# A decoder layer's pair loop: key contraction behind its unit's products, value copy first in unit 1, first norm one unit up, x2's turn ahead of the output projection

## The chip, the cores and the metric

One core of one Trainium2 chip. The metric is the device time of one execution in microseconds (us). The engines are PE (TensorE: matmuls and transposes), DVE (VectorE), ACT (ScalarE), POOL (GpSimd) and SP (SyncE, which issues DMAs). Each works through its own queue in order and waits on semaphores; the queues are written out by hand.

## What is computed

A decoder layer on 16 sequences of 64 tokens with 512 features, in float32:

```python
x = layernorm(x + attention(x))            # 32 query heads, 8 key/value heads of 16, rope, causal
x = layernorm(x + linear_cross_attention(x, ctx))
x = layernorm(x + mixture_of_experts(x))   # 16 experts, top 4, and a shared expert
```

The cross-attention is linear and treats the 64 tokens as channels, the 512 features as positions: `q = softmax(Wq x)` over each head's 64 channels, `k = softmax(Wk ctx)` over the positions, `out = Wout (v k^T) q + b`, and a norm over the 64 channels of each position, scaled by `g`.

## The kernel before, in words

The kernel has two blocks. The first, the pair loop, takes the sequences two at a time (8 pairs of 128 rows) through attention, first norm, cross-attention, second norm and the router's scores. The second routes tokens, runs the experts and the last norm. The change is in the first block alone.

`walk` (L211) emits, on each engine, `attention(0)` and then iterations j = 0 to 9; j = 2 to 5 are a loop of the hardware, the others are written out. One iteration works on four pairs at different stages: attention of pair j+1 (`attend`, j up to 6), keys and queries of pair j (`keys`, j up to 7), the rest of the cross-attention of pair j-1 (`prev`, j from 1 to 8), the scores of pair j-2 (`older`, j from 2). It has eight units u = 0 to 7, and each engine's `iteration` says what it does in each unit, in order. Of each pair there are eight key tiles and eight query tiles (128x512). A key tile is one unit behind in its transposition (`k_tile`), a query tile two units late in its product and two more in its transposition (`q_tile`), so that units 0 and 1 of iteration j still work on query tiles of pair j-1 (`q_runs`).

In each unit PE turns a query tile (`q_turn`, L461), multiplies a key tile (`k_product`, L411), turns the previous key tile (`k_turn`, L422), and multiplies a query tile (`q_product`, L450). These four make 1.7 to 1.8 us. Around them each unit has one piece of something else:

- unit 0: `qkv(j+1)` (L310), then `gate(j-2)` (L490), the router's product;
- unit 1: `k_contract(j-1)` (L430) in front of the four, `turn_qk(j+1)` (L324) behind them. The contraction sums over positions from the turned keys `k_t` into `pf`. It waits for the score copy (`score_out`, ACT), which frees `pf`. The last transpose of `turn_qk` (L333) waits for the value copy (`values`, ACT);
- unit 2: `k_matrix(j-1)` (L442), which reads ACT's copy `kx` of the contraction, then `scores(j+1, 0)` (L336);
- units 3 to 7: the second scores, `final(j-1)`, transposes of the probabilities, `variance`, `weigh_values`, and in unit 7 `out_proj(j+1)` (L379), which waits for ACT's `o_out`, and then `turn_x2(j-1)` (L483), which turns the output of the second norm into `pf`.

ACT, unit 1: `q_tout` and `k_out` (copies of the turned tiles out of PSUM), `kx_out`, `values`, `k_exp`, `q_exp`, `split_x1(j, 0)`. `k_out` of a pair's first key tile overwrites `k_t` and so waits for the contraction of the pair before (L635). ACT, unit 0: `x2t_hi`, `q_tout`, `k_out`, `k_exp`, `q_exp`, `score_out`, `split_c(j, 1)`, `root1(j)`.

The first norm: DVE's `norm1_stats(j)` (L816) in unit 7 of the iteration before, then `root1(j)` (L597, two small activations) on ACT, then DVE's `norm1(j)` (L826) at the head of unit 1, which writes `xres`. From `xres` come `xs` in two halves: `split_x1(j, b)` on ACT (L611), the high part, and on POOL (L1017), the low part. `q_product(j, 0)` in unit 2 needs `xs`.

DVE, units 0 to 2, in order: `x2t_lo`, `q_total`, `k_sums`, `k_max`, `q_max`, `rotate(j+1)` (L774, its last add is L788); `norm1(j)`, `q_total`, `k_max`, `q_max`, `key_blocks(j+1)`; `q_total`, `k_max`, `q_max`, `m_out(j-1)`, `a_softmax(j+1, 0)` (its first reduction is L801). POOL, unit 1: `q_norm` (L991), then `split_x1(j, 0)`.

```python
def k_contract(j):                                   # PE, L430
    pe.wait_ge(s_kts, 8 * j + 8)                     # the pair's key tiles are copied out
    ...
        pe.wait_ge(s_score, j)                       # pf is free
def k_out(j, u):                                     # ACT, L630
    ...
            act.wait_ge(s_kx, j)                     # first tile of a pair: the contraction has read k_t
```

Of the kernel before, what the change touches and what calls it, by code (L numbers as in the profile page):

```python
# [55 lines left out]
def decoder_layer(nc, d):  # L56
    ctx = ExitStack()
    with ctx:
# [183 lines left out]
        with nc.Block() as block:  # L242
# [66 lines left out]
            def _(pe):  # L309
# [120 lines left out]
                def k_contract(j):  # L430

                    pe.wait_ge(s_kts, 8 * j + 8)
                    pe.wait_ge(s_ld_ct, 16 * (j + 1))
                    if due(j):
                        pe.wait_ge(s_score, j)
                    for t in range(4):
                        for b in range(2):
                            mm = pe.matmul(pf[64 * b:64 * b + 64, :], ctxt_st[:, t, 64 * b:64 * b + 64], k_t[:, b, t, :],  # L438
                                           start=(t == 0), stop=(t == 3))
                    mm.then_inc(s_kx, 1)  # L440
# [9 lines left out]
                def q_product(j, u):  # L450

                    b, nt = u // 4, u % 4
                    if nt == 0:
                        pe.wait_ge(s_x1l, 2 * j + b + 1)
                    if due(8 * j + u):
                        pe.wait_ge(s_qsub, 8 * j + u)
                    pe.matmul(px[:, 0:512], xs[:, b, 128 * nt:128 * nt + 128], xwq_h[:], start=True, stop=False)
                    pe.matmul(px[:, 0:512], xs[:, b, 128 * nt:128 * nt + 128], xwq_l[:], start=False,  # L458
                              stop=True).then_inc(s_qmm, 1)
# [40 lines left out]
                def iteration(j, attend, keys, prev, older):  # L500
                    for u in range(8):
                        qj, qu = q_tile(j, u, 0)
                        tj, tu = q_tile(j, u, 2)
                        if prev and u == 1:
                            k_contract(j - 1)
                        if q_runs(j, u, 2, keys, prev):
                            q_turn(tj, tu)
                        if keys:
                            k_product(j, u)
                        if k_runs(u, keys, prev):  # L510
                            k_turn(*k_tile(j, u))
                        if q_runs(j, u, 0, keys, prev):
                            q_product(qj, qu)
                        if prev and u == 5:
                            variance(j - 1)
                        if prev:
                            if u == 2:
                                k_matrix(j - 1)
                            if u == 4:
                                final(j - 1)  # L520
                        if attend:
                            if u == 0:
                                qkv(j + 1)
                            if u == 1:
                                turn_qk(j + 1)
                            if u == 2:
                                scores(j + 1, 0)
                            if u == 3:
                                scores(j + 1, 1)
                            if u == 4:  # L530
                                turn_prob(j + 1, 0)
                                turn_prob(j + 1, 1)
                            if u == 5:
                                turn_prob(j + 1, 2)
                                turn_prob(j + 1, 3)
                            if u == 6:
                                weigh_values(j + 1)
                            if u == 7:
                                out_proj(j + 1)
                        if prev:  # L540
                            if u == 7:
                                turn_x2(j - 1)
                        if older and u == 0:
                            gate(j - 2)

# [4 lines left out]
            def _(act):  # L550
# [161 lines left out]
                def iteration(j, attend, keys, prev, older):  # L712
                    for u in range(8):
                        qj, qu = q_tile(j, u, 0)
                        tj, tu = q_tile(j, u, 2)
                        if older and u == 0:
                            x2t_hi(j - 2)
                        if attend and u == 7:
                            o_out(j + 1)
                        if attend and u == 2:  # L720
                            q_out(j + 1)
                        if q_runs(j, u, 2, keys, prev):
                            q_tout(tj, tu)
                        if k_runs(u, keys, prev):
                            k_out(*k_tile(j, u))
                        if prev:
                            if u == 1:
                                kx_out(j - 1)
                            if u == 5:
                                root_o(j - 1)  # L730
                            if u == 6:
                                root2(j - 1)
                        if attend and u == 1:
                            values(j + 1)
                        if keys:
                            k_exp(j, u)
                        if q_runs(j, u, 0, keys, prev):
                            q_exp(qj, qu)
                        if attend == 2 and u == 7:
                            split_x(j + 2)  # L740
                        if older and u == 0:
                            score_out(j - 2)
                        if keys and prev:
                            if u == 0:
                                split_c(j, 1)
                                root1(j)
                            if u in (1, 2):
                                split_x1(j, u - 1)
                        if prev:
                            if u == 4:  # L750
                                centre(j - 1)
                        if attend:
                            if u in (2, 3):
                                a_exp(j + 1, u - 2)
                            if u == 4:
                                prob_out(j + 1, 0)
                                prob_out(j + 1, 1)
                            if u == 5:
                                prob_out(j + 1, 2)
                                prob_out(j + 1, 3)  # L760
                            if u == 6:
                                split_c(j + 1, 0)
# [10 lines left out]
            def _(dve):  # L773
# [162 lines left out]
                def iteration(j, attend, keys, prev, older):  # L936
                    for u in range(8):
                        qj, qu = q_tile(j, u, 0)
                        tj, tu = q_tile(j, u, 1)
                        if older and u == 0:  # L940
                            x2t_lo(j - 2)
                        if u == 1 and prev and keys:
                            norm1(j)
                        if q_runs(j, u, 1, keys, prev):
                            q_total(tj, tu)
                        if u == 0 and prev:
                            k_sums(j - 1)
                        if keys:
                            k_max(j, u)
                        if q_runs(j, u, 0, keys, prev):  # L950
                            q_max(qj, qu)
                        if prev and u == 2:
                            m_out(j - 1)
                        if prev and u == 6:
                            norm2(j - 1)
                        if attend:
                            if u == 0:
                                rotate(j + 1)
                            if u == 1:
                                key_blocks(j + 1)  # L960
                            if u == 2:
                                a_softmax(j + 1, 0)
                            if u == 3:
                                a_total(j + 1, 0)
                                a_softmax(j + 1, 1)
                            if u == 4:
                                a_total(j + 1, 1)
                            if u == 7:
                                norm1_stats(j + 1)
                        if prev and u == 5:  # L970
                            norm2_stats(j - 1)
# [801 lines left out]
```

## Time and profile before

| | us |
|---|---|
| median of 3 runs (lowest, highest) | 763.53 (761.1, 765.2) |
| the profiled execution's own time | 765.58 |
| its span | 763.7 |
| PE busy in the span | 589.4 (77%) |
| DVE busy | 533.1 (70%) |
| ACT busy | 434.6 (57%) |
| POOL busy | 246.8 (32%) |

The first block ends near 470 us of the span, the second takes the rest. Times of rows are from the span's start. A row of a timeline gives start, length, engine, line, what is written and read, how many, and in brackets how long the engine had been idle and which instruction ended that. Matmuls are pipelined: the next one begins before the modelled end of the last, so steps of PE are best measured from start to start.

### The profile page before, as it was taken

The numbers are of one execution on the slowest core, as the hardware profiler recorded it, in microseconds if no ns is written. First come the engines' busy times: TensorE is split into PE (matmuls) and PEld (weight loads), VectorE is DVE, ScalarE is ACT, GpSimd is POOL, SyncE is SP. The second block draws the span as 40 slices with busy tenths as digits, with TensorE's granted clock in tenths as the row PEclk, the third lists the DMA queues.
The fourth block names the chain that finished last, engine by engine and source line by source line (L and its number), as shares of the span: only waits on it lengthen the run. The fifth ranks groups of instructions, "written<-read, shape, count | busy, mean of one in ns | idle before, by whom it ended". The sixth has DMA issues, their size and how long they took to land. (4 is left out here: it accounts for less than half of the span.)

```text
span 763.7 us, 12841 instructions
## 1 busy us (share of the span) xinstructions
PE 589.4 (77%) x3976; PEld 370.8 (49%) x3984; DVE 533.1 (70%) x881; ACT 434.6 (57%) x838; POOL 246.8 (32%) x268
## 2 busy tenths in 40 slices
PE   3547788888888789888878572839999999999730
PEld 1224444444544445444434331328888888887310
DVE  4625878878787797887865725846777777775566
ACT  3133756657557575585654714136778787786132
POOL 1040434324244243343433210024323333320673
PEclk9878999999999999999998976768999999999955
DMA  8001010010100101065000200426999999994575
GB/s 269 0 1 55 2 56 0 16 42 15 55 0 27 41 14 35 20 207 179 15 0 28 85 14 19 166 97 225 306 321 333 329 321 329 329 314 129 162 228 179
DMA packets 31840, 94.77 MB, mean 124 GB/s; under 512 B 4993, under 2 KB 5633, under 8 KB 28097
## 3 DMA queue, kind: packets, MB, share of 16 engines
q1 hardware_dynamic: 25920, 75.77, 29.6%
q0 software_dynamic: 5888, 18.62, 7.8%
q8 instruction: 16, 0.26, 0.1%
q14 instruction: 16, 0.12, 0.1%
HBM read 73.66 MB, written 20.71 MB: 124 GB/s over the span
## 5 line engine op out<-in xcount | busy, mean ns | idle before, releaser
L994 POOL TENSOR_TENSOR q_e<-q_e,qrec 128x512 f32<-128x512 f32 x64 | 66.8, 1044 | 134.3 <-DVE qrec L855 132.5
L1601 DVE SCALAR_TENSOR_TENSOR w_l<-gu_raw,w_h 128x1024 f16<-128x1024 f32 x52 | 61.4, 1221 | 45.0 <-ACT w_h L1384 44.0
L1687 POOL DMA_INDIRECT xg<-x_rows,at_x x52 | 51.2, 984 | 43.3 <-POOL at_x L1684 43.3
L655 ACT ACTIVATE x_q<-px 128x512 f32<-128x512 f32 x64 | 37.8, 591 | 40.2 <-PE px L466 34.6
L647 ACT ACTIVATE q_e<-q_e 128x512 f32<-128x512 f32 x64 | 40.2, 629 | 27.4 <-DVE q_e L845 26.7
L466 PE MATMUL px<-ident,q_e 128*128 128x128 f32 x256 | 41.4, 286 | 17.2 <-POOL q_e L994 16.0
L627 ACT ACTIVATE k_e<-pk,kmx 128x512 f32<-128x512 f32 x64 | 43.8, 685 | 18.3 <-DVE kmx L836 18.0
L841 DVE TENSOR_REDUCE qmx<-px 128x8 f32<-128x512 f32 x64 | 43.7, 683 | 14.1 <-PE px L458 13.8
L1384 ACT ACTIVATE w_h<-gu_raw 128x1024 f16<-128x1024 f32 x52 | 51.8, 1046 | 0.0
L836 DVE TENSOR_REDUCE kmx<-pk 128x1 f32<-128x512 f32 x64 | 43.2, 675 | 9.7 <-PE pk L419 9.6
L988 POOL TENSOR_TENSOR prob<-prob,arec 128x1024 f32<-128x1024 f32 x16 | 30.4, 1902 | 58.5 <-DVE arec L814 58.5
L850 DVE TENSOR_REDUCE qsum<-q_e 128x8 f32<-128x512 f32 x64 | 42.9, 670 | 9.2 <-ACT q_e L647 9.2
L577 ACT ACTIVATE prob<-prob 128x1024 f32<-128x1024 f32 x16 | 16.9, 1057 | 56.1 <-DVE prob L805 56.1
L466 PEld LDWEIGHTS px<-ident,q_e 128*128 128x128 f32 x256 | 29.3, 143 | 40.1 <-POOL q_e L994 25.9
L1684 POOL COPY at_x<-ids 96x1 uint32 (+1 forms) x52 | 12.5, 240 | 109.0 <-PE pa L1287 73.2
L636 ACT ACTIVATE k_t<-pk 128x512 f32<-128x512 f32 x64 | 38.1, 595 | 14.6 <-PE pk L427 14.0
L845 DVE TENSOR_TENSOR q_e<-px,qmx 128x512 f32<-128x512 f32 x64 | 44.2, 691 | 2.9
L1710 POOL DMA_INDIRECT yg<-y_rows,slot_i x32 | 34.2, 1068 | 35.0 <-DMA y_rows<-ysb 25.6
L427 PE MATMUL pk<-ident,k_e 128*128 128x128 f32 x256 | 39.8, 280 | 0.0
L427 PEld LDWEIGHTS pk<-ident,k_e 128*128 128x128 f32 x256 | 33.1, 145 | 13.0 <-issue 1.4
L438 PE MATMUL pf<-k_t,ctxt_st 128*64 128x512 f32 x128 | 32.6, 655 | 8.3 <-ACT score L684 8.3
L346 PE MATMUL pa<-kbd,q_t 128*128 128x512 f32 x64 | 35.7, 642 | 2.6 <-DVE kbd L794 1.6
(233 smaller groups left out, 1558.1 us busy)
## 6 DMA issues: line engine op xcount, KB each, us to landing
gu_raw<-wgu_dram SPq DMA_DIRECT2D x26, 1024.0 KB, 6.2
dn_raw<-wdn_dram SPq DMA_DIRECT2D x26, 512.0 KB, 7.6
y_rows<-ysb SPq DMA_DIRECT2D x52, 192.0 KB, 7.3
y_rows<-zero SPq DMA_DIRECT2D x1, 6144.0 KB, 28.4
xt_st<-xt_dram SPq DMA_DIRECT2D x8, 256.0 KB, 2.6
ctx_st<-ctx_dram SPq DMA_DIRECT2D x8, 256.0 KB, 3.6
x_st<-x_dram SPq DMA_DIRECT2D x8, 256.0 KB, 2.9
ctxt_st<-ctxt_dram SPq DMA_DIRECT2D x8, 256.0 KB, 2.8
```

What stands on the lines that cost most here:

```text
L427: mm = pe.transpose(pk[:, 512 + 128 * t:640 + 128 * t], k_e[:, u % 2, 128 * t:128 * t + 128], ident[:])
L466: mm = pe.transpose(px[:, 512 + 128 * t:640 + 128 * t], q_e[:, u % 2, 128 * t:128 * t + 128], ident[:])
L627: act.activation(k_e[:, u % 2, :], pk[:, 0:512], ACT.Exp, bias=kmx[:, u:u + 1], scale=-1.0, accum_out=ksum[:, dt, b:b + 1]).then_inc(s_kex ...
L647: act.activation(q_e[:, u % 2, :], q_e[:, u % 2, :], ACT.Exp, scale=1 / WS).then_inc(s_qexp, 1)
L836: dve.tensor_reduce(kmx[:, u:u + 1], pk[:, 0:512], AX.X, ALU.min).then_inc(s_kmax, 1)
L841: dve.tensor_reduce(qmx[:, u, :], q, AX.X, ALU.max).then_inc(s_qmax, 1)
L845: dve.tensor_tensor(q_e[:, u % 2, :].rearrange("p (h d) -> p h d", d=XD), q, qmx[:, u, :].unsqueeze(2).to_broadcast([128, XH, XD]), ALU.su ...
L850: dve.tensor_reduce(qsum[:, u, :], q_e[:, u % 2, :].rearrange("p (h d) -> p h d", d=XD), AX.X, ALU.add).then_inc(s_qsum, 1)
L994: pool.tensor_tensor(q, q, qrec[:, u, :].unsqueeze(2).to_broadcast([128, XH, XD]), ALU.mult).then_inc(s_qnorm, 1)
L1384: act.activation(w_h[:, s, lo:hi], gu_raw[:, s, lo:hi], ACT.Copy, scale=WS).then_inc(s_guh, 1)
L1601: dve.scalar_tensor_tensor(w_l[:, s, lo:hi], gu_raw[:, s, lo:hi], WS, w_h[:, s, lo:hi], ALU.mult, ALU.subtract).then_inc(s_gul, 1)
L1687: pool.indirect_dma_start(xg[0:LANES, q], None, x2_rows, bass.IndirectOffsetOnAxis(ap=at_x[0:LANES, q:q + 1], axis=0)).then_inc(s_ldx[q], 16)
```

## The change

Five moves of calls within the hand-written order, and nothing else; no instruction is added or removed.

- PE: `k_contract(j-1)` from the head of unit 1 to behind that unit's `q_product`; `turn_x2(j-1)` in unit 7 from behind `out_proj(j+1)` to in front of it.
- ACT: `values(j+1)` and `split_x1(j, 0)` to the head of unit 1 (ahead of `q_tout` and `k_out`); `kx_out(j-1)` to the end of unit 1; `root1(j)` in unit 0 from the end to ahead of `k_exp`.
- DVE: `norm1(j)` from the head of unit 1 (behind `rotate`) to unit 0, behind that unit's `q_total`, `k_max` and `q_max` and directly ahead of `rotate(j+1)`.

```diff
--- PE, iteration
-                        if prev and u == 1:
-                            k_contract(j - 1)
                         if q_runs(j, u, 2, keys, prev):
                             q_turn(tj, tu)
...
                         if q_runs(j, u, 0, keys, prev):
                             q_product(qj, qu)
+                        if prev and u == 1:
+                            k_contract(j - 1)
+                        if prev and u == 7:
+                            turn_x2(j - 1)
                         if prev and u == 5:
                             variance(j - 1)
...
                             if u == 7:
                                 out_proj(j + 1)
-                        if prev:
-                            if u == 7:
-                                turn_x2(j - 1)
--- ACT, iteration
+                        if attend and u == 1:
+                            values(j + 1)
+                        if keys and prev and u == 1:
+                            split_x1(j, 0)
...
                         if prev:
-                            if u == 1:
-                                kx_out(j - 1)
...
-                        if attend and u == 1:
-                            values(j + 1)
+                        if keys and prev and u == 0:
+                            root1(j)
                         if keys:
                             k_exp(j, u)
...
                             if u == 0:
                                 split_c(j, 1)
-                                root1(j)
-                            if u in (1, 2):
-                                split_x1(j, u - 1)
+                            if u == 2:
+                                split_x1(j, 1)
+                        if prev and u == 1:
+                            kx_out(j - 1)
--- DVE, iteration
-                        if u == 1 and prev and keys:
-                            norm1(j)
                         if q_runs(j, u, 1, keys, prev):
                             q_total(tj, tu)
...
...
                         if prev and u == 6:
                             norm2(j - 1)
+                        if u == 0 and prev and keys:
+                            norm1(j)
                         if attend:
                             if u == 0:
                                 rotate(j + 1)
```

## Rows read from the trace of the kernel before

**Rows 1.** Busy time by stretch: us, PE, PEld, DVE, ACT, POOL, granted PE clock, DMA share, GB/s.
```profile
92.80:140.30 47.50, 40.39 (x227) 21.52 (x228) 38.12 (x67) 31.07 (x67) 17.88 (x16) 1.00 0.07 23
288.40:337.70 49.30, 41.46 (x246) 22.70 (x247) 40.45 (x68) 31.76 (x69) 18.45 (x17) 1.00 0.22 67
...
386.50:433.50 47.00, 35.46 (x174) 18.86 (x175) 29.24 (x55) 26.61 (x57) 13.90 (x14) 0.86 0.13 45
433.50:470.00 36.50, 20.99 (x115) 9.57 (x113) 11.51 (x22) 10.18 (x22) 4.55 (x6) 0.78 0.04 15
```

**Rows 2.** Groups of PE instructions by line: busy us, mean ns | idle before, releaser.
```profile
L438 PE MATMUL pf<-k_t,ctxt_st 128*64 128x512 f32 x128 | 32.6, 655 | 8.3 <-ACT score L684 8.3
L382 PE MATMUL pa<-wo,o_t 128*128 128x512 f32 x64 | 29.6, 605 | 4.2 <-ACT o_t L594 4.2
L457 PE MATMUL px<-xwq_h,xs 128*128 128x512 f16 x64 | 25.3, 396 | 9.7 <-POOL xs L1021 9.7
L333 PE MATMUL pa<-ident,qk_cos 128*128 128x128 f32 x8 | 2.5, 314 | 6.8 <-ACT vbd L564 6.8
```

**Rows 3.** Timeline of PE from one output projection on, in the loop.
```profile
288.43 3.70 PE L382 MATMUL pa<-wo,o_t 128*128 128x512 f32 x8 [0.56 <-ACT o_t L594]
291.96 0.60 PE L487 MATMUL pf<-ident,x_st 128*128 128x128 f32 x4
292.40 0.60 PE L466 MATMUL px<-ident,q_e 128*128 128x128 f32 x4
...
299.14 3.65 PE L438 MATMUL pf<-k_t,ctxt_st 128*64 128x512 f32 x16 [0.55 <-ACT score L684]
302.72 0.66 PE L466 MATMUL px<-ident,q_e 128*128 128x128 f32 x4
...
310.03 1.09 PE L446 MATMUL pf<-pbd,kx 128*64 128x128 f32 x16
```

**Rows 4.** Timeline of DVE over the same stretch.
```profile
293.72 0.18 DVE L824 BATCH_NORM_AGGREGATE mv<-st 128x2 f32<-128x6 f32 x1
...
297.56 0.69 DVE L845 TENSOR_TENSOR q_e<-px,qmx 128x512 f32<-128x512 f32 x1
...
299.98 1.58 DVE L788 TENSOR_TENSOR qk_cos<-qk_cos,qk_sin 128x640 f32<-128x640 f32 x1
301.48 0.54 DVE L828 TENSOR_SCALAR xres<-y,mv,rstd 128x512 f32 x1
...
313.42 1.23 DVE L801 TENSOR_REDUCE amax<-pa 128x16 f32<-128x1024 f32 x1 [1.18 <-PE pa L346]
```

**Rows 5.** Timelines of ACT, then POOL, over the same stretch.
```profile
299.99 0.20 ACT L602 ACTIVATE rstd<-ln 128x1 f32<-128x1 f32 x1
303.41 0.60 ACT L655 ACTIVATE x_q<-px 128x512 f32<-128x512 f32 x1 [3.22 <-PE px L466]
...
305.25 0.94 ACT L564 ACTIVATE vbd<-pa 64x64 f32<-64x64 f32 x4
306.22 0.69 ACT L627 ACTIVATE k_e<-pk,kmx 128x512 f32<-128x512 f32 x1
...
299.72 1.16 POOL L1014 TENSOR_TENSOR cs<-ctx_st,cs 64x512 f16<-64x512 f32 x1 [2.62 <-ACT cs L609]
303.02 1.04 POOL L994 TENSOR_TENSOR q_e<-q_e,qrec 128x512 f32<-128x512 f32 x1 [2.14 <-DVE qrec L855]
308.29 1.15 POOL L1021 TENSOR_TENSOR xs<-xres,xs 64x512 f16<-64x512 f16 x1 [4.23 <-ACT xs L615]
```

**Rows 6.** Timeline of PE in the last two iterations that contract keys.
```profile
396.15 4.06 PE L438 MATMUL pf<-k_t,ctxt_st 128*64 128x512 f32 x10 [3.08 <-ACT score L684]
...
408.32 1.97 PE L446 MATMUL pf<-pbd,kx 128*64 128x128 f32 x16
...
440.12 5.35 PE L438 MATMUL pf<-k_t,ctxt_st 128*64 128x512 f32 x16 [2.45 <-ACT score L684]
...
452.37 6.38 PE L475 MATMUL pf<-x_q,m_t 128*64 128x512 f32 x16 [0.78 <-ACT x_q L655]
```

## The prediction

> **What bounds the kernel now.** I read the busy time by stretch first. In one iteration of the loop PE is busy 41.5 of 49.3 us, DVE 40.5, ACT 31.8, POOL 18.5, and PE's granted clock is 1.00, its upper level of 2.4 GHz [rows 1]. DMA is busy 9 to 22 per cent, so it is no bound here. PE and DVE are thus within a microsecond of each other, and neither is full: each stands idle some 8 us, because each waits for the other, or for ACT and POOL, at certain places in the order. A change of order can win at most those 8 us an iteration. It can win nothing in the second block, which works on finished data.
>
> Second, which waits are these? The groups by line give them over all iterations: PE waits 6.8 us in front of the last transpose of keys and queries for the value copy (six iterations with a wait of 1.13), 9.7 us in front of the first query product of a pair for POOL's part of `xs` (seven, 1.4 each), 8.3 us in front of the contraction for the score copy, and 4.2 us in front of the output projection for `o_t` [rows 2]. The first three are what the change aims at; the fourth it uses as a place to put something.
>
> Third, the timelines of one iteration show the order behind them [rows 3 to 5]. The contraction takes PE from 299.14 to 302.72, 3.6 us in which ACT gets nothing to do: it is idle for 3.22 us ahead of the copy at 303.41 [rows 3, 5]. Only then come the four tile steps, and ACT copies turned tiles, `kx` and values in a bunch, with the `xs` of the next pair last. The score wait of 0.55 stands in front of all this [rows 3].
>
> **The change, part by part, in one iteration of the loop.** I lay PE's starts out anew, with the old durations, from the output projection at 288.43, which stays where it is.
>
> *x2's turn.* PE idles 0.56 in front of the projection [rows 3]. The turn costs 292.40 - 291.96 = 0.44 and its input is ready a unit earlier (`norm2` is in unit 6). It fits into the wait: PE gains 0.44, and ACT's copy of it is no longer late in unit 0. Unit 0 starts at 291.96.
>
> *Contraction behind the products.* Unit 1's four steps begin at about 299.14 - 0.55 - 0.44 = 298.15 and take 1.8. What they need is there: the query subtraction starts at 297.56 and lasts 0.69 [rows 4], and the last of the four comes 1.3 after the unit's start, at 299.5. The score copy runs under the four steps, so its wait is gone. The contraction runs from 299.95 for 3.58, to 303.53. The wait that this adds is ACT's: `k_out` of tile 0 overwrites `k_t` and cannot start before 303.6, and behind it in ACT's queue stand `k_exp(j, 1)`, `q_exp` and `kx_out`. `k_out` 0.5 and `k_exp` 0.69 with the read of its sum (0.85 in all, an estimate) release the second key product at 305.0, against 306.22 + 0.85 = 307.1 before [rows 5].
>
> *Values first in unit 1.* The copy of 0.94 [rows 5] waits for DVE's rotation, whose last multiplication ends where the add starts, 299.98, now some 0.5 later because `norm1` (0.54) goes in front [rows 4]: 300.5. It ends at 301.4, two microseconds before PE asks for it at 304.0. The wait of 1.13 is gone, and it costs ACT nothing, since it falls into the 3.22 of idleness.
>
> *Norm and root a unit up.* The aggregate ends at 293.90 [rows 4]. The root used to end at 300.19 [rows 5] only because it stood behind the scores and `split_c`; ahead of `k_exp` it ends at about 294.5. `norm1` then runs at 298.3, behind the subtraction, and its 0.54 leaves its old place at 301.48 [rows 4]. DVE does the same work in the same stretch. The add of the rotation starts 0.5 later, but it lasts 1.58 because it ends 0.7 after POOL's split of 299.72 to 300.88 [rows 4, 5], so it may end at the old time, or 0.5 later. I take the bounds 0 and 0.5, and the nearer row says 0.
>
> *`xs`.* ACT's part now runs at 301.4 to 302.0. POOL has `q_norm` first, before at 303.02 to 304.06 [rows 5], now the same or a little earlier, then the split of 1.15: ready at 305.3 at the latest, before 309.44 [rows 5]. PE asks for it at 305.9. No wait, with a margin of 0.6.
>
> *The sum of one iteration.* Contraction to 303.53, turns of keys and queries 0.6 to 304.1, query turn 0.45, wait for the exponent to 305.0, three steps to 306.3, `kx` copied by 306.1: `k_matrix` starts at 306.2 instead of 310.03 [rows 3], and the softmax's first reduction, which waited 1.18 for PE, at 309.6 instead of 313.42 [rows 4]. DVE gets there at 309.1 to 309.6 by its own work. **3.8 us** are won; of the waits 0.44 + 0.55 + 1.13 + 1.4 the sum is 3.5, the rest is the latency that a matmul behind a wait pays. From there on the order is the old one and all engines move together, so the gain is kept.
>
> *The other iterations.* Iteration 0 has no pair before it: nothing. Iteration 1 has no score wait: 0.44 + 1.13 + 1.3 = 2.8. Iterations 2 to 5: 4 x 3.8 = 15.2. Iteration 6, not in the loop, with a score wait of a few tenths: 3.6. Iteration 7 has no attention. The contraction starts as before, about 396.2, but the four steps are already done, so that `k_matrix` follows after the contraction, `k_out`, `k_exp` and three steps: 402.6 at the full rate of 3.58, 405.5 at the 0.406 a matmul of its first ten [rows 6] throughout. Before, 408.32 [rows 6]. That is 2.8 to 5.7; I take 5.0, since the wait of 3.08 that went before is cut in two by the four steps. Iteration 8: the last query product used to follow the contraction, and its whole chain (maximum, subtraction, exponent, sum, reciprocal, norm, turn, copy) followed from 445.5 to the final product at 452.37 [rows 6], 6.9 us. Now the chain runs under the contraction and only `kx`, `k_matrix`, one turn and its copy are left, 3.0: 4.0 gained.
>
> *PE's rate at the end.* The final product of the last pair takes 6.38 behind a stretch in which PE mostly waited; the clock of the last stretch is 0.78 on average [rows 1, 6]. The same sixteen matmuls of the same shape as the contraction take 3.65 at the upper level [rows 3]. With the chain gone PE works almost without a break from 440 to 448. Bounds: 0, and 6.38 - 3.65 = 2.7; I take 2.7, because the contraction before it ends at the upper level in its 5.35 [rows 6]. The Trainium skill ("TensorE: Matmul & The Clock Gate", section "What's actually happening") says that the clock is set by how busy the engine was lately, idle meaning half rate. By that rule the final product runs at full rate here, and the rows agree in direction.
>
> **Sum.** 2.8 + 15.2 + 3.6 + 5.0 + 4.0 + 2.7 = 33.3 us. The profiled execution took 765.58; 732.3 is left. It stands 2.05 above the median of the runs, 763.53, against which the forecast is 730.2, rounded **730 us**.
>
> **Rivals.**
> *A. ACT is held by `k_out`.* If the contraction ends 2 us later than I have it, everything behind `k_out` is 2 us late, and PE waits for `k_exp(j, 1)` in unit 2. For it: `k_out` carried no such wait in time before, and three things that PE needs now queue behind it. Against: ACT was idle there anyway [rows 5]. Per iteration 1.8 instead of 3.8; 5 x 2 less, and 2 less in iteration 7: 742.
> *B. The `xs` wait comes back.* POOL's split stands behind `q_norm`, and my margin is 0.6. If POOL is 2 us later, 1.4 of the gain is lost in seven iterations: 740. Against: `q_norm` is released by DVE no later than before.
> *C. Slower: PE's rate falls.* If the contraction and unit 1's steps, 6 us at the upper level, ran at 1.2 GHz in the loop, they would take 6 more, against 3.8 won: 2.2 lost in each of five iterations, and with nothing won elsewhere 774. It decides from 3.8 us of work at half rate on. For: the contraction did run at half rate behind waits of 3.08 and 2.45 [rows 6]. Against: in the loop the clock is 1.00 with waits of up to 1.4 [rows 1, 2], and the change shortens them.
> *D. The waits only change their names:* DVE, at 40.5 of 49.3 [rows 1], takes over. Then the reduction at 313.42 [rows 4] would hardly move: within 3 us of before. Against: DVE's own waits in that stretch add up to the same 3.8.
>
> **Chances.** Forecast (34 us, give or take 6) 0.80; A 0.08; B 0.05; C 0.03; D 0.04. A difference under 0.5 per cent, 3.8 us, is about what a measurement of this kernel cannot tell from no change. Faster: forecast, A, B and a little of D, 0.94; same 0.03; slower 0.03. The range: below, the upper bounds in iteration 7 (0.7 more), 0.4 more in each of five iterations, and runs that differ by 2 us: 725. Above, no gain of rate (2.7), the lower bound in iteration 7 (2.2), 0.5 less in each of five (the DVE bound), reaching to B: 740.
>
> **What would show it.** In the profile after: the three waits of PE near zero; an iteration of 45.5 us instead of 49.3; `k_matrix` about 18 us after the output projection's start instead of 21.6; a new wait of ACT's key copy for the contraction; x2's turn ahead of the projection with no gap; the last final product in some 3.7 us. It would be wrong if the `xs` wait stays, if PE waits over 1 us for `k_e` in unit 2, or if the softmax's reduction stops waiting for PE and yet comes later than 309.6.

## The result, and the profile after

The changed kernel takes 730.2 us (median of 4 runs, 727.99 to 734.76) against 763.27 us: a ratio of 0.9575, 95% interval 0.9519 to 0.9631, faster. The forecast was 730, between 725 and 740. The profiled execution took 728.68 us, its span is 726.2; before, 765.58 and 763.7.

Where did the time go? First the busy time by stretch of the changed kernel: iteration 1, an iteration of the loop, iteration 7 with the start of 8, the end of the first block.

```profile
93.10:138.00 44.90, 40.56 (x231) 22.00 (x231) 37.81 (x67) 31.03 (x67) 17.81 (x16) 1.00 0.07 24
274.90:320.50 45.60, 41.19 (x248) 22.47 (x248) 39.76 (x68) 31.63 (x69) 18.42 (x17) 1.00 0.24 72
365.90:412.40 46.50, 31.95 (x202) 17.35 (x203) 32.46 (x63) 29.05 (x63) 15.17 (x15) 1.00 0.13 46
412.40:436.00 23.60, 13.25 (x84) 6.10 (x82) 7.78 (x17) 8.03 (x17) 3.25 (x4) 0.82 0.06 23
```

An iteration of the loop is 45.60 long instead of 49.30, with nearly the same busy time of PE (41.2 against 41.5), DVE (39.8 against 40.5), ACT and POOL [rows 1]. Little got cheaper; idle time went away. Which idle time, the groups of PE's instructions say:

```profile
L466 PE MATMUL px<-ident,q_e 128*128 128x128 f32 x256 | 40.5, 281 | 21.1 <-POOL q_e L996 20.3 <-ACT x_q L654 0.8
...
L382 PE MATMUL pa<-wo,o_t 128*128 128x512 f32 x64 | 29.6, 605 | 1.6 <-ACT o_t L593 1.0
...
L438 PE MATMUL pf<-k_t,ctxt_st 128*64 128x512 f32 x128 | 29.2, 598 | 0.0
...
L418 PE MATMUL pk<-cs,xwk_h 128*128 128x512 f16 x64 | 24.8, 387 | 10.7 <-ACT k_e L626 10.6
L457 PE MATMUL px<-xwq_h,xs 128*128 128x512 f16 x64 | 24.5, 383 | 0.0
...
L333 PE MATMUL pa<-ident,qk_cos 128*128 128x128 f32 x8 | 2.2, 272 | 0.0
```

The waits of 8.3, 9.7 and 6.8 us in front of the contraction, the query product and the last transpose [rows 2] are zero; that in front of the output projection fell from 4.2 to 1.6. The contraction's mean fell from 655 to 598 ns, so it also runs at the upper clock level more often. Two groups took a little of it over: L418, which waits for ACT's exponent, and L466, which waits for POOL's `q_e`, waited 10.7 and 21.1 here. Before it was 9.7 and 17.2:

```profile
L466 PE MATMUL px<-ident,q_e 128*128 128x128 f32 x256 | 41.4, 286 | 17.2 <-POOL q_e L994 16.0 <-ACT x_q L655 1.2
...
L418 PE MATMUL pk<-cs,xwk_h 128*128 128x512 f16 x64 | 25.3, 395 | 9.7 <-ACT k_e L627 9.3
```

The order behind this, in one loop iteration. PE:

```profile
274.14 0.60 PE L487 MATMUL pf<-ident,x_st 128*128 128x128 f32 x4
274.87 3.70 PE L382 MATMUL pa<-wo,o_t 128*128 128x512 f32 x8
...
286.31 3.65 PE L438 MATMUL pf<-k_t,ctxt_st 128*64 128x512 f32 x16
289.90 0.66 PE L330 MATMUL pa<-ident,qk_cos 128*128 128x128 f32 x4
290.39 0.27 PE L333 MATMUL pa<-ident,qk_cos 128*128 128x128 f32 x1
...
291.40 0.39 PE L418 MATMUL pk<-cs,xwk_h 128*128 128x512 f16 x1 [0.29 <-ACT k_e L626]
...
292.27 0.38 PE L457 MATMUL px<-xwq_h,xs 128*128 128x512 f16 x1
...
292.80 1.09 PE L446 MATMUL pf<-pbd,kx 128*64 128x128 f32 x16
```

Then the timelines of DVE, ACT and POOL over the same stretch:

```profile
284.61 0.54 DVE L830 TENSOR_SCALAR xres<-y,mv,rstd 128x512 f32 x1
...
286.71 1.29 DVE L790 TENSOR_TENSOR qk_cos<-qk_cos,qk_sin 128x640 f32<-128x640 f32 x1
...
296.19 1.22 DVE L803 TENSOR_REDUCE amax<-pa 128x16 f32<-128x1024 f32 x1 [0.61 <-PE pa L346]
...
286.71 0.94 ACT L563 ACTIVATE vbd<-pa 64x64 f32<-64x64 f32 x4 [0.63 <-DVE qk_sin L786]
287.68 0.63 ACT L614 ACTIVATE xs<-xres 64x512 f16 x1
...
290.07 0.60 ACT L635 ACTIVATE k_t<-pk 128x512 f32<-128x512 f32 x1 [1.14 <-PE pf L438]
...
286.16 1.16 POOL L1016 TENSOR_TENSOR cs<-ctx_st,cs 64x512 f16<-64x512 f32 x1 [2.61 <-ACT cs L608]
...
290.38 1.16 POOL L1023 TENSOR_TENSOR xs<-xres,xs 64x512 f16<-64x512 f16 x1 [0.34 <-POOL q_e L996]
```

While PE contracts (286.31 to 289.9), ACT copies values and splits `xs`; only then does it stand still, for the 1.14 that the contraction makes the key copy wait. Before, ACT stood idle for 3.22 in the same place and did all of it afterwards [rows 5]. That is the greater part of the change in one picture.

The last two iterations that contract keys, on PE:

```profile
373.84 0.66 PE L466 MATMUL px<-ident,q_e 128*128 128x128 f32 x4 [1.39 <-POOL q_e L996]
...
375.73 3.65 PE L438 MATMUL pf<-k_t,ctxt_st 128*64 128x512 f32 x16
...
382.21 1.09 PE L446 MATMUL pf<-pbd,kx 128*64 128x128 f32 x16
...
413.23 3.65 PE L438 MATMUL pf<-k_t,ctxt_st 128*64 128x512 f32 x16
...
420.03 3.65 PE L475 MATMUL pf<-x_q,m_t 128*64 128x512 f32 x16 [0.78 <-ACT x_q L654]
```

All three long products take 3.65 here. Before, the two later ones took 5.35 and 6.38 [rows 6]. Of the contraction of iteration 7, rows 6 show ten of the sixteen records, because that view ends in the middle of it; the whole took 5.35 too:

```profile
396.15 5.35 PE L438 MATMUL pf<-k_t,ctxt_st 128*64 128x512 f32 x16 [3.08 <-ACT score L684]
```

### The profile page after: what moved, and what is told of

The parts are those of the page before. It is cut to its first block and busy times, and to the rows that moved or that the text cites. A ratio compares the mean times of both kernels' runs of the same rounds, so it can differ in the third digit from the quotient of the medians.

```text
span 726.2 us, 12849 instructions
## 1 busy us (share of the span) xinstructions
PE 576.0 (79%) x3984; PEld 364.2 (50%) x3984; DVE 528.8 (73%) x881; ACT 433.7 (60%) x838; POOL 245.8 (34%) x268
## 5 line engine op out<-in xcount | busy, mean ns | idle before, releaser
L466 PE MATMUL px<-ident,q_e 128*128 128x128 f32 x256 | 40.5, 281 | 21.1 <-POOL q_e L996 20.3
L626 ACT ACTIVATE k_e<-pk,kmx 128x512 f32<-128x512 f32 x64 | 44.1, 688 | 18.0 <-DVE kmx L838 17.8
L466 PEld LDWEIGHTS px<-ident,q_e 128*128 128x128 f32 x256 | 29.1, 142 | 41.8 <-POOL q_e L996 31.3
L576 ACT ACTIVATE prob<-prob 128x1024 f32<-128x1024 f32 x16 | 16.9, 1057 | 53.0 <-DVE prob L807 53.0
L635 ACT ACTIVATE k_t<-pk 128x512 f32<-128x512 f32 x64 | 38.4, 600 | 13.4 <-PE pf L438 10.7
L1392 ACT ACTIVATE xg_h<-pa 128x384 f16<-128x384 f32 x52 | 22.8, 489 | 25.5 <-PE pa L1289 25.5
```

The source lines that it names most:

```text
L466: mm = pe.transpose(px[:, 512 + 128 * t:640 + 128 * t], q_e[:, u % 2, 128 * t:128 * t + 128], ident[:])
L626: act.activation(k_e[:, u % 2, :], pk[:, 0:512], ACT.Exp, bias=kmx[:, u:u + 1], scale=-1.0, accum_out=ksum[:, dt, b:b + 1]).then_inc(s_kex ...
```

## The experiments

The measure that tells most is the distance between the starts of two output projections in the loop: 49.30 us before (the last of four, which fall from 49.50), 45.61 in the changed kernel, where the four agree to 0.02. The timed executions spread by several us (see the end of this section). Each experiment but one starts from the changed kernel.

**Contraction in front again**

```diff
+ if prev and u == 1: k_contract(j - 1)     # PE: ahead of q_turn
- if prev and u == 1: k_contract(j - 1)     # PE: behind q_product
                                            # ACT: kx_out again directly behind k_out
```

> The changed kernel with its contraction alone put back: at the head of unit 1 on PE, kx_out directly behind k_out on ACT; all else as changed. Theory (each part removes a wait of its own, and the contraction's share is the score wait and the unit's latency): an iteration of the loop takes 46.3 to 46.9 us against 45.61 in the changed kernel, iterations 7 and 8 lose 9 to 12 us together, and the whole is 12 to 18 us slower than the changed kernel, some 742 to 748. Rival (the contraction's place is what makes all the other moves work): an iteration goes back to 48.5 or more, and the whole to 755 or more. The wait in front of the contraction is back at 0.4 to 0.6 in both; the waits for values and xs stay gone in the first.

749.57 us, ratio 0.9813 (0.9794 to 0.9832). An iteration takes 46.76, 1.15 more, as the theory had it and far from the rival's 48.5, and the waits for values and `xs` stay gone. So the other moves, without the contraction's, win 2.54 of the 3.69 us (49.30 less 45.61), as much as the waits of 1.13 and 1.40 that PE had for values and `xs` before. The end takes 14.0 more (4.3 in iteration 7, 7.2 in iteration 8, 2.5 in the last final product), against 9 to 12, and the whole lies above the 742 to 748: the end loses the rates too (its contractions take 5.11 and 5.35, the last product 6.14). The score wait came back larger than either case said:

```profile
289.18 3.65 PE L438 MATMUL pf<-k_t,ctxt_st 128*64 128x512 f32 x16 [0.98 <-ACT score L683]
```

0.98 is the old 0.55 [rows 3] and the 0.44 by which x2's turn now lets PE arrive earlier: a wait swallows what is won ahead of it.

**Values behind `k_out` again**

```diff
- if attend and u == 1: values(j + 1)       # ACT: head of unit 1
+ if attend and u == 1: values(j + 1)       # ACT: behind k_out
```

> The changed kernel with values(j+1) alone put back on ACT behind k_out of unit 1. Theory (k_out now waits for the contraction, and all that stands behind it is held until then): the copy can start only when the contraction has been read, PE waits 1.1 to 2.1 us in front of the last transpose of keys and queries in each of six iterations, 6 to 10 us in all, some 736 to 741. Rival (the wait moves where PE would have waited for ACT's exponent anyway): 0 to 1 us, 730 to 731.

738.09 us, ratio 0.9664 (0.9646 to 0.9681); an iteration takes 46.59, 0.98 more. The wait is back, a little below the range:

```profile
295.35 0.33 PE L333 MATMUL pa<-ident,qk_cos 128*128 128x128 f32 x1 [1.00 <-ACT vbd L563]
```

The rival is out: the wait of 0.29 for ACT's exponent, in which the delay could have hidden, is gone, and an iteration is still 0.98 longer.

**Norm, root and first split at their old places**

```diff
- root1(j) in unit 0 ahead of k_exp; norm1(j) in unit 0; split_x1(j, 0) at the head of unit 1
+ root1(j) at the end of unit 0; norm1(j) at the head of unit 1; split_x1(j, 0) at the end of unit 1
```

> The changed kernel with norm1, root1 and split_x1(j, 0) all put back at their old places. Theory: the first query product of a pair waits for xs again, and longer than the 1.4 of before, because ACT's split now stands behind a k_out that waits for the contraction: 1.4 to 2.5 us in each of seven iterations, 10 to 17 us in all, some 740 to 747. Rival (xs is covered by the key product and the exponent's wait): under 3 us, up to 733.

744.93 us, ratio 0.9762 (0.9736 to 0.9787). The group of the query product:

```profile
L457 PE MATMUL px<-xwq_h,xs 128*128 128x512 f16 x64 | 25.0, 391 | 10.0 <-POOL xs L1020 10.0
```

1.4 a pair, and an iteration takes 47.4, 1.8 more (one took 48.97, see below). The theory holds, but these are three moves at once. The next two take them apart.

**Norm and root alone at their old places** (the split stays in front)

```diff
- root1(j) in unit 0 ahead of k_exp; norm1(j) in unit 0
+ root1(j) at the end of unit 0; norm1(j) at the head of unit 1
```

> The changed kernel with norm1 and root1 alone put back (norm behind the rotation at the head of unit 1 on DVE, root at the end of unit 0 on ACT), while split_x1(j, 0) stays ahead of k_out on ACT. Theory of the prediction (norm and split are one step): part of the xs wait returns, 0.5 to 1 us in each of seven iterations, 734 to 737. Rival (only the split's place ahead of the k_out that waits matters, the norm's place is worth nothing): 45.6 us an iteration, no xs wait, 729 to 731.5.

**The first split alone at its old place** (norm and root stay a unit up)

```diff
- if keys and prev and u == 1: split_x1(j, 0)       # ACT: head of unit 1
+ if keys and prev and u == 1: split_x1(j, 0)       # ACT: end of unit 1
```

> The changed kernel with split_x1(j, 0) alone put back to the end of unit 1 on ACT; norm1 and root1 stay a unit up. Theory after the runs so far (the norm's place is worth nothing, the split's place ahead of the k_out that waits is worth all of it): as with norm, root and split all put back, an iteration of 47.4 us against 45.6, a wait for xs of 1.4 to 1.6, 742 to 746 in all. Rival (norm and split share the gain): 46.0 to 46.8 an iteration, 733 to 739.

Norm and root: 45.62 an iteration, no `xs` wait; the split: 47.33 an iteration, 9.5 us of `xs` wait, 745.29 us (ratio 0.9748, 0.9732 to 0.9763), as with all three put back. So the norm's place is worth nothing measurable in the loop, and the split's place ahead of the waiting `k_out` is worth all 1.7. My theory for the norm fell, its rival is shown.

The time of the kernel with the late norm, 732.79 us (ratio 0.9584, 0.9559 to 0.961), lay in neither range. The timeline of PE in its iteration 7:

```profile
375.04 0.83 PE L466 MATMUL px<-ident,q_e 128*128 128x128 f32 x4 [1.39 <-POOL q_e L995]
375.66 0.63 PE L418 MATMUL pk<-cs,xwk_h 128*128 128x512 f16 x1
...
378.36 3.85 PE L438 MATMUL pf<-k_t,ctxt_st 128*64 128x512 f32 x16
```

and its busy time by stretch:

```profile
373.00:375.00 2.00, 0.56 (x16) 0.47 (x16) 1.97 (x6) 0.44 (x1) 1.04 (x1) 1.00 0.00 0
375.00:378.40 3.40, 3.36 (x14) 1.92 (x14) 1.39 (x3) 2.17 (x7) 1.03 (x1) 0.56 0.00 0
```

PE has the same order and the same wait of 1.39 as in the changed kernel (373.84 above), but the granted clock is 0.56, nearly the lower level of 1.2 GHz, for 3.4 us. Iteration 7 is 1.62 longer for that alone, and iteration 8 1.71 (its contraction takes 5.35).

**x2's turn behind the projection again**

```diff
- if prev and u == 7: turn_x2(j - 1)        # PE: behind q_product
+ if prev and u == 7: turn_x2(j - 1)        # PE: behind out_proj
```

> The changed kernel with turn_x2(j-1) alone put back behind the output projection. Theory: the projection waits for o_t again by 0.4 to 0.6, and the turn's 0.44 comes behind it: 0.44 a loop iteration, some 2.6 us in six, 732.5 to 733. Rival (the turn only took the place of a wait that DVE's pace makes up elsewhere): 45.6 an iteration as in the changed kernel, 730.

732.72 us, ratio 0.9593 (0.9575 to 0.961); 46.05 an iteration, 0.44 more to the hundredth, the group wait for `o_t` back at 4.2. The theory holds by the iteration; the time alone would not tell this kernel from the changed one, whose two medians are 730.2 and 733.35 (below).

**The contraction alone, from the kernel before**

```diff
- if prev and u == 1: k_contract(j - 1)     # PE: ahead of q_turn
+ if prev and u == 1: k_contract(j - 1)     # PE: behind q_product
```

> The kernel before with one move of the change alone: the contraction behind its unit's query product on PE; ACT, DVE and x2's turn as before. Theory (the contraction's gain needs the other moves, since kx_out, values and the split stand behind a k_out that now waits for it): the score wait of 0.55 goes, the waits for values and xs grow to 2 or more, and an iteration takes 49 to 50.5 us against 49.3; iterations 7 and 8 gain 6 to 10: 753 to 762. Rival (the moves are independent): an iteration of 48.5, and 745 to 750 in all.

756.43 us, ratio 0.9891 (0.9862 to 0.9921). An iteration takes 49.09, only 0.21 less than before; the end gives the rest (9.3 us less from the last output projection to the last final product's end). Two waits of PE in one loop iteration:

```profile
305.44 0.33 PE L333 MATMUL pa<-ident,qk_cos 128*128 128x128 f32 x1 [1.48 <-ACT vbd L564]
...
308.69 0.39 PE L457 MATMUL px<-xwq_h,xs 128*128 128x512 f16 x1 [1.40 <-POOL xs L1021]
```

They grew from 1.13 to 1.48 and stayed at 1.40, less than I had written, but they eat nearly all of the 0.55. The theory holds in the loop: without ACT's reordering, the move only changes which wait comes last. Taken away from the changed kernel, the same move cost 1.15. The parts do not add: singly undone they cost 1.15 + 0.98 + 1.72 + 0 + 0.44 = 4.29, together they gain 3.69.

**The contraction in front in iteration 8 alone**

```diff
+ if prev and not keys and u == 1: k_contract(j - 1)   # PE: ahead of q_turn
- if prev and u == 1: k_contract(j - 1)                # PE: behind q_product
+ if prev and keys and u == 1: k_contract(j - 1)
                                                       # ACT: kx_out behind k_out in iteration 8
```

> The changed kernel with the contraction in front, as before, in iteration 8 alone (kx_out behind k_out there). Everything up to iteration 7 is as in the changed kernel. Prediction's sizes: the last final product starts 4.0 us later and takes 6.4 instead of 3.65, 6.7 us in all, some 737. Rival 1 (its rate comes from what ran before in iteration 7, which is now denser): it takes 3.65 to 4.5, and the whole loses 4 to 6. Rival 2 (the contraction runs slow again too, as it did in the kernel before): 8 to 9 us, 738 to 739.

738.38 us, ratio 0.9673 (0.9634 to 0.9712). The timeline of PE:

```profile
413.03 5.35 PE L438 MATMUL pf<-k_t,ctxt_st 128*64 128x512 f32 x16 [2.45 <-ACT score L685]
...
425.30 6.35 PE L475 MATMUL pf<-x_q,m_t 128*64 128x512 f32 x16 [0.78 <-ACT x_q L656]
```

and its busy time over the last product, at a granted clock of 0.57:

```profile
425.30:431.70 6.40, 6.35 (x16) 1.89 (x16) 0.00 (x0) 0.01 (x1) 0.00 (x0) 0.57 0.06 24
```

The contraction starts when it did in the changed kernel (413.03 and 413.23) and takes 1.70 longer; the last final product ends 8.0 us later. So a denser iteration 7 and all before it are not enough: rival 2, with the last product at about the 6.4 of the prediction's sizes.

**The same, with PE's waits filled**

```diff
+ def fill(j, n):  # n x pe.matmul(pk[0:64, 0:512], ctxt_st[:, i % 4, 0:64], k_t[:, 0, i % 4, :])
+ fill(j - 1, 10)                  # ahead of k_contract in iteration 8
+ fill(j - 1, 9)                   # behind k_matrix in iteration 8
```

> The kernel with the contraction in front in iteration 8 alone, and added to it matmuls whose result nobody reads, written to the key products' idle bank: ten in the wait of 2.45 us in front of that contraction, nine in the wait of 2.25 behind k_matrix. They take 0.22 us each at the upper level and delay nothing. Theory (PE's rate there hangs on PE having stood idle just before): the contraction takes 3.65 instead of 5.35 and the last final product 3.65 to 4.5 instead of 6.35, some 3.5 to 4.4 us less than without the fill, 734 to 735. Rival (the rate hangs on something else, such as the thin stretch from iteration 7 on, or differs from execution to execution by chance): 5.35 and 6.35 stay, 738.

745.38 us, ratio 0.9758 (0.9721 to 0.9795): slower, as the fill did not fit into the waits. First the timeline of PE, then the busy time by stretch over the first fill, the contraction and the last product:

```profile
410.73 8.37 PE L446 MATMUL pk<-k_t,ctxt_st 128*64 128x512 f32 x19
...
435.06 3.65 PE L481 MATMUL pf<-x_q,m_t 128*64 128x512 f32 x16 [0.78 <-ACT x_q L665]
```

```profile
410.70:418.50 7.80, 7.80 (x22) 2.52 (x19) 2.49 (x7) 0.70 (x2) 2.08 (x2) 1.00 0.00 0
418.50:423.00 4.50, 4.50 (x20) 1.58 (x19) 0.00 (x0) 0.00 (x0) 0.00 (x0) 1.00 0.00 0
433.60:438.70 5.10, 4.32 (x21) 1.68 (x20) 0.00 (x0) 0.60 (x1) 0.00 (x0) 1.00 0.00 0
```

The expected time was mis-sized twice: each of these float32 matmul calls leaves two records (the contraction's eight calls are its sixteen), and these, which all go to one half of PE's columns, take 0.44 a record instead of 0.23. The contraction, with the last of the fill's records still among its own, takes 4.45. But what the run was for is answered. With PE working in place of waiting the clock is 1.00 in all three stretches and the last product, behind the same wait of 0.78, takes 3.65 and not 6.35. The rate at the end hangs on PE having worked shortly before. The Trainium skill ("TensorE: Matmul & The Clock Gate", section "What's actually happening") says that the clock follows how busy PE has been recently. This run agrees.

The other traces bear this out for the last product: it takes 3.65 in all ten with the contraction behind the products in iteration 8, and 6.38, 6.14 and 6.35 in the three with it in front and no fill. What the fill does not decide is the case of the late norm above, where PE's work and waits were the same as in the changed kernel and the rate was not.

**A version that goes further: `k_matrix` and `m_out` in unit 3**

```diff
- if u == 2: k_matrix(j - 1)       # PE;  DVE: if prev and u == 2: m_out(j - 1)
+ if u == 3: k_matrix(j - 1)       # PE;  DVE: if prev and u == 3: m_out(j - 1)
```

> The changed kernel with k_matrix and m_out moved from unit 2 to unit 3. In the changed kernel DVE waits 0.6 us for PE's first scores and PE waits 0.9 us for ACT's probabilities in the second scores. Theory (k_matrix, 1.1 us, stands on the path to the first scores, and fits into a wait later): 0.6 to 1 us less in each of six iterations, 724 to 727. Rival (m_out, which final needs, comes late and PE waits for it, or DVE becomes the bound): 729 to 733.

727.04 us, ratio 0.9502 (0.9472 to 0.9531). An iteration takes 45.20: 0.41 less, not the 0.6 to 1 of the theory. The groups of PE:

```profile
L466 PE MATMUL px<-ident,q_e 128*128 128x128 f32 x256 | 40.7, 282 | 23.7 <-POOL q_e L996 21.9 <-ACT x_q L654 1.6
...
L345 PE MATMUL pa<-mask_k,mask_q 128*128 128x512 bf16 x32 | 12.8, 401 | 5.5 <-DVE prob L807 3.9 <-DVE kbd L796 1.4
```

The wait for `prob` fell from 9.3 to 3.9, and the final product starts 0.94 earlier behind the projection; half of that is lost again before the next projection: over the whole, the waits for `q_e` grow from 20.3 to 21.9, those of the transposes for POOL's `prob` (L364) from 9.7 to 10.8, and those for ACT's `osq` (L481) from 3.4 to 4.6. Iteration 8 became 0.66 longer, since `kx` is on its path. Hence the next one.

**The same while there is attention, and the changed kernel once more**

```diff
- if u == 2: k_matrix(j - 1)
+ if u == (3 if attend else 2): k_matrix(j - 1)        # m_out on DVE alike
```

> The changed kernel with k_matrix and m_out in unit 3 as long as there is attention, in unit 2 in iterations 7 and 8. Theory: 45.20 us an iteration as with the move everywhere, and without the 0.66 us that the move cost in iteration 8: some 3.2 us less than the changed kernel, 726 to 727.5. Rival (the difference of 3 us between the two kernels was the granted clock of the ends and not the move): as the changed kernel in the same rounds.

> The changed kernel once more, unaltered, beside the others. If the two microseconds between it and the kernel with norm and root put back come from the granted clock of the ends (iteration 0, iterations 7 and 8, second block) and not from the schedule, its executions spread from 728 to 734 with a median of 729 to 732, an iteration of the loop stays at 45.61, and the length of the contractions of iterations 7 and 8 may differ from the 3.65 of the first profile.

Version 727.83 us (725.57 to 732.16), ratio 0.9546 (0.952 to 0.9571); changed kernel 733.35 us (728.92 to 733.82), ratio 0.9582 (0.9555 to 0.9609). In the traces an iteration takes 45.20 and 45.62, and from the first output projection to the end of the last final product it is 373.80 and 376.80 us: the version is 3.0 us shorter. The timed runs point the same way, but the two intervals still overlap, and both medians lie above what was expected, by 0.3 and 1.35.

The changed kernel itself spreads. Of its nine executions four have a mean granted clock of 0.932 or 0.933 and take 727.99 to 729.96; five have 0.919 to 0.925 and take 731.72 to 734.76. Both profiles are of executions with 0.932 and 0.933, with 45.6 us an iteration. No trace shows one with the lower clock, so where it loses the time stays open.

## Why the prediction was right

**The iteration.** The layout of starts from old durations held within 0.3 us. Offsets from the start of the output projection, predicted and measured (288.43 and 274.87 taken off):

| | predicted | after |
|---|---|---|
| `norm1` writes `xres` | 9.9 | 9.74 |
| contraction | 11.5 | 11.44 |
| value copy | 12.1 | 11.84 |
| `k_out`, held by the contraction | 15.2 | 15.20 |
| second key product, held by `k_exp` | 16.6 | 16.53 |
| `xs` complete (290.38 + 1.16) | 16.9 at the latest | 16.67 |
| query product asks for `xs` | 17.5 | 17.40 |
| `k_matrix` | 17.8 | 17.93 |
| softmax's first reduction | 21.2 | 21.32 |

The margin of `xs` was 0.7 for a predicted 0.6, the new wait for the exponent 0.29. The rotation's add, where I took 0 between 0 and 0.5, started 0.29 later but took 1.29 instead of 1.58. POOL's split (286.16 to 287.32) overlaps 0.61 of it, before 0.90; that this is the cause fits the numbers, but no run tests it. Rival A is out (1.14 on ACT, 0.29 on PE), B is out (no `xs` wait), D is out: the reduction comes 3.67 earlier behind the projection's start, and of DVE's waits ahead of it, which add up to 3.45 in the trace of before and not to 3.8, 0.61 are left.

**The sum.**

| | predicted | in the traces |
|---|---|---|
| iteration 1 | 2.8 | 2.55 |
| iterations 2 to 5 | 15.2 | 15.00 |
| iteration 6 | 3.6 | 3.37 |
| iteration 7 | 5.0 | 5.62 |
| iteration 8 | 4.0 | 6.10 |
| rate of the last final product | 2.7 | 2.73 |

Iteration 7 ends here with the start of its final product, iteration 8 with the start of the last one. With 0.3 lost ahead of iteration 1, the traces give 35.1 up to the end of the last final product, against 33.3. **The mis-sized term is iteration 8.** I counted the chain alone and took the contraction's 5.35 as given. The chain gave 3.75 of the 6.10, near the 4.0; 0.65 was won ahead of the contraction, and the contraction itself ran at the upper level, 1.70 less.

That 1.70 is not the order's alone. The query steps in front of the contraction take the place of the wait of 2.45, but one wait of 1.39 stays, and the rate behind it differs. In the kernel with the late split, whose iteration 8 is the same program, the same wait led to 5.35:

```profile
427.78 0.66 PE L466 MATMUL px<-ident,q_e 128*128 128x128 f32 x4 [1.39 <-POOL q_e L994]
...
428.84 5.35 PE L438 MATMUL pf<-k_t,ctxt_st 128*64 128x512 f32 x16
```

With the late norm it was 5.35 as well and with all three put back 5.07, but 3.65 in the changed kernel both times and with the values put back. In those three iteration 8 is still 4.4 to 4.5 shorter than before. So some 4.4 come with the order, and the 1.70 comes on top in some traces. What decides it is not shown.

Iteration 7 likewise came out near its upper bound of 5.7, since its contraction ran at the full rate from the start. Its lower bound of 2.8 was too low: it rested on the 0.406 of the first ten records, and all sixteen took 5.35 and not 6.5, which makes it 4.0.

That the median hit 730 has some luck in it. The first block won 1.8 more than I had. From profile to profile the spans differ by 37.5; the 2.4 beyond the 35.1 lie behind the last final product, which the change does not touch and which takes between 302.1 and 306.0 over all traces of this case (304.9 before, 302.5 after). And the median of nine executions of both sets, 731.72, lies 1.5 above the first four. The ratio, 0.9575 and then 0.9582, stands for 31 to 33 us.

**What the prediction did not say** is which part earns what. It listed the waits as if each move removed its own. For values and `xs` together that holds: the other moves win 2.54 without the contraction's, the two waits of before. The contraction's own gain depends on them: 0.21 without the other moves, 1.15 on top of them. x2's 0.44 in turn depends on the contraction's move, since in its absence the score wait swallows it (0.98). The norm's and root's move earns nothing once the split is in front. As the prediction had it, the danger was what queues behind `k_out`; put back there singly, values and split cost 0.98 and 1.72 an iteration.

**Rival C, in small.** PE's rate did not fall in the changed kernel's loop. It did once in the loop of each of the two kernels with the split at the end of unit 1. A stretch of the one with the split alone put back, behind its `xs` wait:

```profile
207.90:210.00 2.10, 2.10 (x18) 1.69 (x18) 1.38 (x2) 0.67 (x3) 0.32 (x1) 0.50 0.00 0
```

That iteration took 48.90 instead of 47.33. So the rate can fall in the loop, at 1.6 us a time, in one iteration of four; the rival needed it in each, at over 3.8 us.

## What to carry to other kernels

When a move makes an instruction wait, look first at what stands behind it on its engine, and move that ahead in the same change: here the contraction's move was worth 0.2 us alone and 1.15 with the copies moved, and the others without it 2.5. Lay the engines out anew from old durations, start by start; the offsets came out within 0.3 us. And where PE has thin stretches, filling a wait with work that is due anyway can pay twice: the last product took 3.65 instead of 6.14 to 6.38 in every trace of that order, and the contraction ahead of it 3.65 in some.

## What the runs showed that was not expected

- The same iteration 8, with the same wait of 1.39 in front of its contraction, ran it in 3.65 in the changed kernel and in 5.35 in the kernels with the late norm and with the late split. In iteration 7 PE's order and waits (0.57 and 1.39 us) were the same with the late norm as in the changed kernel, and the granted clock on the way to the contraction was 0.56 and 1.00. A few us of a total are decided this way.
- Products of 64 columns that alternate between PE's two column halves take 0.23 us a record (3.65 for sixteen), those that all go to one half 0.44 (8.37 for nineteen), at the same granted clock of 1.00. That fits halves which work side by side; the nineteen also all write to one place, and no run separates the two.
- Moving `norm1` a unit up, which looks like taking work off the path to `xs`, changed an iteration by 0.01 us.
